# A four-layer decoder block on eight cores: maxima of half the heads beside exponentials of the others in the first cross attention, weights applied in four 32-column tiles, weight quantisation and convolutions placed anew

## The chip, the cores and the metric

The kernel runs on the 8 NeuronCores of one Trainium2 chip. Each core works on one of the 8 batch elements and never talks to another. The metric is the device time in microseconds (us) of the slowest core. Engines are named as the profile names them: PE (TensorE, matmuls), DVE (VectorE), ACT (ScalarE), POOL (GpSimd) and SP (SyncE, which only issues transfers here). A bank is one of the 8 PSUM banks of 128 x 512 fp32.

## The reference

The reference is a decoder of 4 layers on x (8, 128, 256): every layer is attention, cross attention and a feed-forward part, each on a layer norm of x and added to it. What this change touches is, in order: the first cross attention (L0x), the microscaled weights of the feed-forward part of layer 1 (L1F), the int8 weights of the cross attention of layer 1 (L1x), and the convolution of the last cross attention (L3x), whose input is the context alone.

```python
x = x + L0_attn(layernorm(x))
x = x + L0_xattn(layernorm(x), ctx, mask, mask, Wq, bq, Wk, bk, Wv, bv)   # L0x
x = x + L0_ffn(layernorm(x))                                             # L0F
x = x + L1_attn(...);  x = x + L1_xattn(...);  x = x + L1_ffn(...)       # L1, L1x, L1F
x = x + L2_attn(...);  x = x + L2_xattn(...);  x = x + L2_ffn(...)       # L2, L2x, L2F
x = x + L3_attn(...);  x = x + L3_xattn(ctx, ctx, layernorm(x), ssm, D); x = x + L3_ffn(...)

# L0x: 256 channels are the tokens, 128 tokens are the features, 16 heads of 8
q, k, v = (W @ t + b  for W, t in ((Wq, target), (Wk, source), (Wv, source)))   # [128, 256]
dot  = einsum('bhdt,bhds->bhts', q, k) / sqrt(8)
dot  = mask * dot - (1 - mask) * 1e6
amap = softmax(dot, axis=-1) * mask
out  = einsum('bhts,bhds->bhdt', amap, v)

# L1F: the weights go through _q_w, blocks of 32 along the last axis
q = round(x / scale) * scale, clipped, with scales from the exponents of block maxima
# L1x: q = _qdq(x) @ _qdq(wq).T ; out = _qdq(o) @ _qdq(wp).T     (int8 fake quantisation)
# L3x: kv[i, j, h, l] = ctx[h, i, l] * ctx[h, j, l], convolved along l with ssm[h], plus kv * D
```

## The kernel before

Everything is one straight program for each engine, written out by hand: `tensor_program`, `scalar_program`, `vector_program`, `gpsimd_program` and `sync_program`. An engine runs its program in the order of the text, and waits on semaphores. `inc(key)` marks an instruction, `w.wait_ge(*at(key))` waits for the mark. `take(b, *until)` in the PE program takes PSUM bank b, waiting first for the mark that its last holder gave. So nothing is reordered: a wait holds up all that stands behind it on its engine. `warm(bk, n)` issues n bf16 fillers of 512 columns, whose results nobody reads.

The stages follow one another (L0, L0x, L0F, L1, ...), tied by the layer norm: DVE takes statistics, POOL computes the root (`rstd_of`), DVE writes h, PE transposes it (`features`), ACT copies it (`hT_copy`).

**L0x.** PE projects q into banks (`QBANK`), and for accuracy ACT and DVE split q and k into a high and a low part that lie in 32-partition slots of `qR` and `kR`, one slot for each r in 0..3, 25 rows used. The four slots are four row tiles of the PE array. The scores are computed twice: rows first, in 4 groups g of 8 matmuls, of which DVE takes the maxima (L1175, 16 reductions of 128x512); PE transposes the negated maxima, ACT and DVE split them in two (L916, `max_lo` L1149); then the transposed scores (`scores(g)`, 8 groups of 4 matmuls) plus the maxima through `pick` (`less_max`), ACT exponentiates (L951, 16 of 128x512), and `weigh(g)` multiplies by the values. All 16 maxima come before the first exponential. `weigh` uses `v64`: for each head a 64-column stationary tile with 8 columns of values and 8 of ones, so that a matmul gives both the weighted values and the sums; 32 fp32 matmuls of 256 columns, all into bank 1. At its end ACT copies the sums (L933), DVE takes reciprocals and multiplies in four 32-row pieces (L1188).

**Side work.** It has no stage of its own. `mx_weight(i)`, i = 0..11, quantises a twelfth of the L1F weights: DVE computes (L1319 to L1326, four instructions of 128x512), POOL adds and subtracts (L1583, L1585), PE transposes (L678), ACT copies. `mx_blocks(n)`, run before i = 0, 4 and 8, takes block maxima of a third (L1298, four reductions and four small ones). `q8_weight(n)`, n = 0, 1, quantises an L1x weight (DVE L1226 to L1237, PE L596, ACT L1003). `conv_diagonal` (DVE L1447, 16 small instructions) and `conv(g)` (PE, 12 fp32 matmuls of 64 columns each, g = 0..3) prepare L3x; POOL writes their input `kv` (L1632). `l1x_kv` are the keys and values of L1x. In the kernel before, weights 0 to 4 are quantised by DVE during the exponentials of L0x, 5 and 6 after its norm, 7 to 9 before the maxima of L1, 10 and 11 after those of L1x.

## Time and profile before

| | us |
|---|---|
| median of 3 runs | 298.02 (297.92 to 298.77) |
| the profiled execution, device time | 298.08 |
| its slowest core (core 1), first to last instruction | 296.2 |
| core 0 | 290.3 |
| the other six cores | 290.0 to 294.0 |

On core 1 PE is busy for 259.9 us (88%), DVE for 175.6 (59%), ACT for 69.3 (23%), POOL for 68.0 (23%). The chain that ended last runs over PE for 53% of the span, over DVE for 24%, and 12% is issue. A busy share is an average over stages with different limits, and a PE that runs fillers counts as busy. All times below are of core 1 and count from its first instruction; the profiled execution's own time is 1.8 us above that core's span.

### The profile page before, as it was taken

The numbers are of one execution on the slowest core, as the hardware profiler recorded it, in microseconds if no ns is written. First come the engines' busy times: TensorE is split into PE (matmuls) and PEld (weight loads), VectorE is DVE, ScalarE is ACT, GpSimd is POOL, SyncE is SP. The second block draws the span as 40 slices with busy tenths as digits, with TensorE's granted clock in tenths as the row PEclk, the third lists the DMA queues.
The fourth block names the chain that finished last, engine by engine and source line by source line (L and its number), as shares of the span: only waits on it lengthen the run. The fifth ranks groups of instructions, "written<-read, shape, count | busy, mean of one in ns | idle before, by whom it ended". The sixth has DMA issues, their size and how long they took to land.

```text
span 296.2 us, 4214 instructions; the slowest of 8 cores (290.0 to 296.2 us)
## 1 busy us (share of the span) xinstructions
PE 259.9 (88%) x1738; PEld 194.6 (66%) x1738; DVE 175.6 (59%) x344; ACT 69.3 (23%) x154; POOL 68.0 (23%) x80
## 2 busy tenths in 40 slices
PE   6996799998987679879889988987999999699686
PEld 4873365665956377658458566855899986386265
DVE  1548899928549997358358926163254642647812
ACT  2125043433212140312132200402131202130021
POOL 5010036530944600006602300000004403000600
PEclk9968557999999959997598799798999999959999
DMA  6999994009946600400000000023000000000000
GB/s 130 271 213 336 337 341 155 2 0 315 385 155 219 199 0 3 124 2 1 0 0 2 0 0 2 0 53 162 0 2 2 1 0 2 0 2 0 0 0 18
DMA packets 7674, 25.44 MB, mean 86 GB/s; under 512 B 1748, under 2 KB 5076, under 8 KB 6246
## 3 DMA queue, kind: packets, MB, share of 16 engines
q1 hardware_dynamic: 7656, 25.18, 26.5%
q8 instruction: 13, 0.21, 0.3%
q14 instruction: 5, 0.04, 0.0%
HBM read 25.05 MB, written 0.13 MB: 85 GB/s over the span
## 4 chain that ended last, share of the span: by engine, by line
PE 53%; DVE 24%; issue 12%; POOL 4%; ACT 3%; DMA 2%; SPq 0%; POOLq 0%; DVEq 0%; ACTq 0%
PE bank L293 51%; DVE ng L1200 2%; DVE ng L1175 2%; DVE mxw L1321 2%; DMA w<-in_w 2%; POOL E L1570 2%; DVE mxw L1323 1%; DVE mxw L1319 1%; DVE o L1210 1%; POOL rstd L1578 1%; DVE mxl L1268 1%; DVE h L1118 1%; DVE mxw L1326 1%; PE bank L678 1%; DVE mxb L1298 1%
## 5 line engine op out<-in xcount | busy, mean ns | idle before, releaser
L293 PE MATMUL bank<-identb 128*128 128x512 bf16 x189 | 54.5, 428 | 1.8 <-DVE ng L1200 1.7
L1578 POOL TENSOR_TENSOR rstd<-ve,mhalf 128x1 f32<-128x1 f32 x12 | 6.6, 550 | 125.4 <-DVE ve L1114 125.3
L293 PEld LDWEIGHTS bank<-identb 128*128 128x128 bf16 x189 | 18.8, 107 | 22.6 <-issue 6.2
L1583 POOL TENSOR_TENSOR mxw<-mxw 128x512 f32<-128x512 f32 x13 | 18.6, 1434 | 63.8 <-DVE mxw L1326 52.9
L293 PE MATMUL bank<-hT,w 128*128 128x128 f32 x172 | 22.2, 290 | 3.2 <-ACT hT L894 1.8
L293 PEld LDWEIGHTS bank<-hT,w 128*128 128x128 f32 x172 | 21.1, 203 | 4.6 <-issue 2.4
L293 PE MATMUL bank<-nm,pick 64*128 64x128 f32 (+1 forms) x96 | 18.5, 353 | 4.7 <-DVE nm L1149 4.7
L293 PEld LDWEIGHTS bank<-nm,pick 64*128 64x128 f32 x96 | 16.4, 256 | 8.1 <-DVE nm L1149 7.4
L894 ACT COPY hT<-bank 128x128 f32<-128x128 f32 x22 | 4.8, 269 | 61.1 <-PE bank L314 61.1
L1200 DVE TENSOR_REDUCE ng<-bank 128x4 f32<-128x512 f32 x16 | 9.9, 682 | 14.6 <-PE bank L293 14.6
L293 PE MATMUL bank<-w2f,mxT 128*64 128x256 f32 x64 | 18.4, 441 | 0.0
L1210 DVE RECIPROCAL o<-bank 64x128 f32<-64x128 f32 x12 | 10.6, 922 | 11.5 <-PE bank L293 11.4
L1585 POOL TENSOR_TENSOR mxq<-mxw 128x512 bf16<-128x512 f32 x12 | 16.6, 1383 | 0.9
L293 PEld LDWEIGHTS bank<-mxraw 128*128 128x128 f32 x96 | 13.7, 223 | 1.1 <-ACT w0f L991 0.8
L293 PE MATMUL bank<-mxraw 128*128 128x64 f32 x96 | 13.8, 306 | 0.7 <-ACT w0f L991 0.7
L293 PEld LDWEIGHTS bank<-w2f,mxT 128*64 128x64 f32 x64 | 9.4, 157 | 6.3 <-issue 2.8
L1321 DVE TENSOR_TENSOR mxw<-mxraw,mxb 128x512 f32<-128x512 f32 x12 | 13.6, 1130 | 0.0
L1110 DVE BATCH_NORM_STATS2 stats<-bank 128x6 f32<-128x256 f32 x8 | 3.5, 432 | 16.2 <-PE bank L293 16.2
L293 PE MATMUL bank<-w1x,w2f 128*128 128x128 f32 x112 | 12.7, 275 | 0.0
L293 PEld LDWEIGHTS bank<-w1x,w2f 128*128 128x128 f32 x112 | 12.6, 192 | 0.0
L1323 DVE SCALAR_TENSOR_TENSOR mxw<-mxw,mxb 128x512 f32<-128x512 f32 x12 | 12.5, 1040 | 0.0
L962 ACT ACTIVATE E<-bank 128x512 f32<-128x512 f32 x16 | 8.9, 600 | 8.3 <-PE bank L293 8.3
(255 smaller groups left out, 461.8 us busy)
## 6 DMA issues: line engine op xcount, KB each, us to landing
w2f<-in_w2f SPq DMA_DIRECT2D x1, 4104.0 KB, 17.7
mxraw<-in_mx SPq DMA_DIRECT2D x3, 1024.0 KB, 21.0
w0f<-in_w0f SPq DMA_DIRECT2D x3, 1024.0 KB, 16.8
w<-in_t SPq DMA_DIRECT2D x3, 768.0 KB, 4.6
w<-in_w SPq DMA_DIRECT2D x1, 2048.0 KB, 27.9
w0f<-in_w2f SPq DMA_DIRECT2D x1, 2048.0 KB, 7.8
mxraw<-in_ssm SPq DMA_DIRECT2D x1, 2048.0 KB, 9.6
w<-in_w SPq DMA_DIRECT2D x4, 256.0 KB, 5.4
```

Source lines behind the costliest of these rows:

```text
L293: return e.matmul(out, lhsT, rhs, start=start, stop=stop, skip_group_check=True)
L894: e.copy(hT[:, c, :], psum[4 * c][:, 0:128]).then_inc(*inc("hT", L, c))
L962: e.activation(head_view(E[:, :], L, r), psum[4 + r][:, :].rearrange("p (a b w) -> p a b w", a=2, b=2), ACT.Exp, scale=0.25).then_inc(*inc ...
L1175: e.tensor_reduce(ng[:, o_:o_ + 5:4], psum[4 * (g % 2) + r][:, :].rearrange("p (c s) -> p c s", c=2), AX, ALU.max, negate=True).then_inc(* ...
L1200: e.tensor_reduce(head_view(ng[:, 0:16], L, r)[:, :, :, 0], psum[r][:, :].rearrange("p (a b w) -> p a b w", a=2, b=2), AX, ALU.max, negate ...
L1210: e.reciprocal(o[mine, c * 128:c * 128 + 128], u[other, c, :]).then_inc(*inc("rec", L, a, c))
L1321: e.tensor_tensor(u3, s3, hi, ALU.min).then_inc(*inc("mxu", *key, 1))
L1323: e.scalar_tensor_tensor(out=c3, in0=c3, scalar=kc, in1=a, op0=ALU.mult, op1=ALU.max).then_inc(*inc("mxu", *key, 2))
L1570: e.tensor_tensor(pd[:, s, :, :], y5[:, c, s, :, :], qv[:, s, :].unsqueeze(2).broadcast_to([128, 8, 8, 8]), ALU.mult).then_inc(*inc("pq", ...
L1578: e.tensor_tensor(rstd[:, :], ve[:, :], mhalf[:, :], ALU.pow).then_inc(*inc("rstd", L))
L1583: e.tensor_tensor(u, u, c, ALU.add).then_inc(*inc("mxp", *key))
L1585: e.tensor_tensor(dst, u, c, ALU.subtract).then_inc(*inc("mxo", *key))
```

## The change

1. **L0x, maxima and exponentials.** The heads are split by column pair cp. The groups of row scores now run cp first, and after the 8 maxima of the first half their own transposition and split (`turn_max(0)`, `max_hi0`, `max_lo0`, into an 8-row table for each half) the exponentials of that half begin; the maxima of the other half run beside them. `MAXB` and `EXPB` name the banks.
2. **L0x, weights on values.** `v64` gives way to `v32` (32 columns for each head, values only) and `ones32`. The output has four 32-row parts, one for each r: 64 fp32 matmuls of 32 x 256, in runs of four over r, into bank 3. The sums land in the rows of their values, so the copies of the sums go, and the division is one reciprocal and one multiplication on 128 rows.
3. **L0, L0x, keys.** The bias of the keys and the mask were one fp32 matmul with 2 rows each; now the mask is a bf16 matmul with 1 row, and the bias is added by ACT and DVE when they split k, in pieces of 256 columns.
4. **Side work.** DVE: block maxima 0 and weights 0, 1 after the maxima of L0x; 2, 3 after its norm; block maxima 1 after the gates of L0F; 4, 5, then 6 before the maxima of L1; `q8_weight(0)` and 7 after `max_lo` of L1; block maxima 2 and 8 before the maxima of L1x; `q8_weight(1)`, 9, 10 after; 11 in L1F; `conv_diagonal` from L1 to L2. PE, POOL and ACT follow; weights 2 and 3 are transposed between the gates and the down projection of L0F, 8 to 10 and `q8_weight(1)` before the output projection of L1x. The four convolutions go from L1F and L2x all into L2x, and the fillers ahead of L2x and L2F are cut from 7 to 1. POOL writes `kv` in L2.

```diff
-        TURN0 = {1: 0, 2: 1, 3: 2, 5: 3}
+        MAXB = [(0, 1, 2, 3), (4, 5, 6, 7), (0, 1, 2, 3), (0, 1, 2, 0)]
+        EXPB = [(5, 6, 7, 4), (5, 6, 7, 4), (1, 2, 5, 6), (7, 4, 0, 1)]
+        MXBANK = {1: 1, 2: 1, 3: 2, 4: 0}
-        FILL = {..., "L2x": 7, "L2F": 7, ...}
+        FILL = {..., "L2x": 1, "L2F": 1, ...}
...
# tensor_program, L0x
+                def turn_max(cp):
+                    bk = take(4 - 4 * cp, "maxlo0", cp)
+                    warm(bk, FILL_MAXIMA["L0x"])
+                    for r in range(4):
+                        w.wait_ge(*at("negmax0", 2 * cp + 1, r))
+                    for tc in range(2):
+                        o_ = tc * 16 + 8 * cp
+                        i = e.transpose(bk[0:8, tc * 128:tc * 128 + 128], ng[:, o_:o_ + 8], ident[:, :])
+                    i.then_inc(*inc("maxT0", cp))
+                def weigh(u):
+                    cp, s = u // 2, u % 2
...
                     for k in range(2):
                         for c in range(2):
-                            i = mm(psum[1][64 * cp:64 * cp + 64, c * 256:c * 256 + 256],
-                                   v64[:, (s * H + hd) * 64:(s * H + hd) * 64 + 64], E0[:, s, hd, :], ...)
+                            for r in range(4):
+                                hd, cc = 4 * r + 2 * cp + c, 2 * cp + c
+                                w.wait_ge(*at("exp0", u, r))
+                                lhsT = ones32[...] if k else v32[...]
+                                i = mm(psum[3][SLOT * r:SLOT * r + 32, k * 256:k * 256 + 256], lhsT, E0[:, s, hd, :], ...)
...
+                for g in range(3):
+                    most(g, range(4))
+                turn_max(0)
+                scores(0, range(3))
+                less_max(0, range(3))
...
+                take(3, "o", "L0x")
+                weigh(0)
+                turn_max(1)
+                scores(2, range(4))
+                less_max(2, range(4))
+                scores(3, range(3))
+                less_max(3, range(3))
+                weigh(1)
+                scores(3, (3,))
+                less_max(3, (3,))
+                weigh(2)
+                weigh(3)
...
# vector_program
-                w.wait_ge(*at("sums0", 3))
-                e.reciprocal(q8t[:, :], q8t[:, :]).then_inc(*inc("rec", "L0x", 3))
+                w.wait_ge(*at("pv0", 3))
+                e.reciprocal(q8t[:, :], psum[3][:, 256:512]).then_inc(*inc("rec", "L0x", 3))
...
-                for a in range(4):
-                    e.tensor_tensor(o[place(a), :], psum[1][place(a), ...], q8t[place(a), :], ALU.mult)
+                e.tensor_tensor(o[:, :], psum[3][:, 0:256], q8t[:, :], ALU.mult).then_inc(*inc("o", "L0x"))
...
             l0x()
-            for i in range(5):
+            mx_blocks(0)
+            for i in range(2):
                 mx_weight(i)
             l0x_out()
...
# scalar_program
-            l0x_sums(range(2, 4))
```

On PE in L0x, between the last maxima and the end of the weighing. `qR,kR` are the transposed scores, `kR,qR` the row scores, `nm,pick` the maxima, `w2f` the exponentials, `mxT` the values, `wpT` the ones, `mxq` a quantised weight, `identb` alone a filler. Before:

```order
L293 MATMUL bank<-nm,pick 128x256 x12
L293 MATMUL bank<-w2f,mxT 64x256 x4
L293 MATMUL bank<-qR,kR 128x256 x4
L293 MATMUL bank<-nm,pick 128x256 x4
L293 MATMUL bank<-w2f,mxT 64x256 x4
L293 MATMUL bank<-qR,kR 128x256 x4
L293 MATMUL bank<-nm,pick 128x256 x4
L678 MATMUL bank<-identb,mxq 128x128 x4
```

After:

```order
L287 MATMUL bank<-w2f,mxT 32x256 x8
L287 MATMUL bank<-w2f,wpT 32x256 x8
L287 MATMUL bank<-identb 128x512 x4
L436 MATMUL bank<-ident,ng 8x128 x2
L287 MATMUL bank<-qR,kR 128x256 x8
L287 MATMUL bank<-nm,pick 128x256 x8
L287 MATMUL bank<-qR,kR 128x256 x6
L287 MATMUL bank<-nm,pick 128x256 x6
```

The weighing has become runs of sixteen 32-column matmuls, the transposition of the second half's maxima stands between them, and the transposes of quantised weights have left.

On DVE, the end of L0x. `ng` are the maxima, `nm` their low parts, `mxb` the block maxima, `mxw` a weight being quantised. Before:

```order
L1162 SCALAR_TENSOR_TENSOR qR<-bank,l0b,E 128x256 x4
L1175 TENSOR_REDUCE ng<-bank 128x2 x16
L1149 TENSOR_TENSOR nm<-bank,nm 16x256
L1298 TENSOR_REDUCE mxb<-mxraw 128x16 x4
```

After:

```order
L1176 TENSOR_REDUCE ng<-bank 128x2 x2
L1166 SCALAR_TENSOR_TENSOR qR<-bank,l0b,E 128x256 x2
L1176 TENSOR_REDUCE ng<-bank 128x2 x7
L1181 TENSOR_TENSOR nm<-bank,nm 8x256
L1176 TENSOR_REDUCE ng<-bank 128x2 x7
L1181 TENSOR_TENSOR nm<-bank,nm 8x256
L1315 TENSOR_REDUCE mxb<-mxraw 128x16 x4
```

The low part of the first half's maxima stands after the ninth reduction, and the second one ahead of all side work.

## Rows read from the trace of the kernel before

**Rows 1.** All cores: span and mean granted clock of the slowest
```profile
core 1: 296.2 us, clock 0.885
```

**Rows 2.** Chain that ended last, L0x: start us, us, what
```profile
36.67 12.69 PE bank L293 x42
...
65.93 1.76 DVE q8t L1183
...
72.41 0.34 PE bank L314
```

**Rows 3.** Timeline of PE, L0 and L0x: start us, us, instruction, records (two a fp32 matmul)
```profile
12.36 2.43 PE L293 MATMUL bank<-tables 2*128 2x256 f32 x8
...
51.92 0.73 PE L293 MATMUL bank<-nm,pick 64*128 64x256 f32 x4
...
61.37 3.67 PE L293 MATMUL bank<-w2f,mxT 128*64 128x256 f32 x16
```

**Rows 4.** Windows of core 1: stretch, busy PE, PEld, DVE, ACT, POOL, granted clock, DMA, GB/s
```profile
28.00:36.00 8.00, 6.57 (x34) 2.88 (x38) 6.92 (x12) 0.19 (x1) 0.00 (x0) 0.50 0.98 331
...
160.00:170.00 10.00, 9.49 (x46) 6.80 (x47) 9.71 (x17) 1.40 (x3) 4.69 (x7) 0.66 0.00 0
```

**Rows 5.** Timeline of ACT, L0x: the first six exponentials
```profile
37.50 3.05 ACT L951 ACTIVATE w2f<-bank 128x512 f32<-128x512 f32 x6 [1.33 <-PE bank L293]
```

**Rows 6.** Timeline of PE, L0F and L1x: fp32 without tiles, then in four row tiles
```profile
73.35 7.38 PE L293 MATMUL bank<-hT,w0f 128*128 128x128 f32 x64 [0.51 <-ACT hT L894]
...
127.45 1.17 PE L293 MATMUL bank<-w,qT 16*128 16x128 f32 x32 [0.74 <-ACT qT L982]
```

**Rows 7.** Timeline of DVE, L0x: start us, us, instruction, idle before and its releaser
```profile
25.28 9.65 DVE L1175 TENSOR_REDUCE ng<-bank 128x2 f32<-128x512 f32 x16
...
36.65 2.46 DVE L1298 TENSOR_REDUCE mxb<-mxraw 128x16 f32<-128x512 f32 x4
...
39.82 0.42 DVE L1319 TENSOR_SCALAR mxw<-mxraw 128x512 int32<-128x512 int32 x1
...
41.95 0.42 DVE L1319 TENSOR_SCALAR mxw<-mxraw 128x512 int32<-128x512 int32 x1
...
46.25 0.41 DVE L1319 TENSOR_SCALAR mxw<-mxraw 128x512 int32<-128x512 int32 x1
...
68.17 1.78 DVE L1188 TENSOR_TENSOR o<-bank,q8t 32x256 f32<-32x256 f32 x4
```

**Rows 8.** Timeline of POOL, L0F: the last quantised weight there
```profile
80.41 1.26 POOL L1585 TENSOR_TENSOR mxq<-mxw 128x512 bf16<-128x512 f32 x1
```

**Rows 9.** Timeline of DVE, L1
```profile
86.16 0.54 DVE L1118 TENSOR_SCALAR h<-bank,mv,rstd 128x256 f32<-128x256 f32 x1 [0.67 <-POOL rstd L1578]
...
95.39 0.68 DVE L1195 COPY kT<-bank 128x512 f32<-128x512 f32 x1
...
102.35 0.67 DVE L1226 TENSOR_REDUCE q8s<-w1x 128x2 f32<-128x512 f32 x1
...
104.89 0.28 DVE L1149 TENSOR_TENSOR nm<-bank,nm 16x128 fp32r<-16x128 f32 x1
```

**Rows 10.** Timeline of PE, L1x: transposes of quantised weights
```profile
118.45 0.39 PE L678 MATMUL bank<-identb,mxq 128*128 128x128 bf16 x4
119.51 0.40 PE L678 MATMUL bank<-identb,mxq 128*128 128x128 bf16 x4 [0.68 <-ACT mxT L1012]
...
141.51 0.59 PE L678 MATMUL bank<-identb,mxq 128*128 128x128 bf16 x4 [1.52 <-POOL mxq L1585]
```

**Rows 11.** Timeline of DVE, L1F: the first gate
```profile
156.52 0.69 DVE L1331 TENSOR_TENSOR gated<-E,bank 128x512 f32<-128x512 f32 x1 [2.69 <-ACT E L999]
```

**Rows 12.** Timeline of PE, L1F and L2x
```profile
148.31 2.79 PE L293 MATMUL bank<-mxraw 128*128 128x64 f32 x24
...
202.34 0.33 PE L728 MATMUL bank<-ident,x 128*128 128x128 f32 x1 [0.81 <-ACT x L1068]
...
205.09 3.18 PE L293 MATMUL bank<-identb 128*128 128x512 bf16 x7
```

More of the change, by code:

```diff
@@ L146, in bias @@
             return row[:, at0 + o:at0 + (size if n is None else o + n)]
[L148 to L153 removed]
+        one, one128 = ones[64:65, :], ones[64:65, 0:128]
+        at24, masked = bias("at24").bitcast(BF), bias("masked").bitcast(BF)
         w0 = sb("w0", 2048 + 1152)
@@ L281, in build @@
         AFTER = {p: L for p, L in zip(STAGES, STAGES[1:])}
-        FILL = {"L0x": 4, "L0F": 8, "L1": 7, "L1x": 10, "L2": 7, "L2x": 7, "L2F": 7, "L3": 7, "L3q": 4, "L3x": 7, "L3F": 8}
+        FILL = {"L0x": 4, "L0F": 8, "L1": 7, "L1x": 10, "L2": 7, "L2x": 1, "L2F": 1, "L3": 7, "L3q": 4, "L3x": 7, "L3F": 8}
         FILL_MAXIMA = {"L0x": 4, "L1": 5, "L1x": 4, "L2": 4, "L3": 5}
@@ L457, in l0x @@
-                scores(0)
-                bk = take(0, "maxlo", "L0x")
-                warm(bk, FILL_MAXIMA["L0x"])
-                w.wait_ge(*at("negmax0", 3, 3))
-                for tc in range(2):
-                    i = e.transpose(bk[0:16, tc * 128:tc * 128 + 128], ng[:, tc * 16:tc * 16 + 16], ident[:, :])
-                i.then_inc(*inc("maxT", "L0x"))
-                scores(1)
-                scores(2)
-                for g in range(3):
-                    less_max(g)
-                take(1, "o", "L0x")
@@ L662, in l0f @@
                         i.then_inc(*inc("gate0", half, n))
+                for i in range(2, 4):
+                    mx_weight(i)
                 bk = residual("L0F", 3)
@@ L812, in l2f, with conv @@
                 i.then_inc(*inc("down", "L2F"))
-            def conv(g, heads=range(4)):
-                bk = psum[7] if heads[0] else take(7, "y", g)
+            def conv(g):
+                bk = take(7 - g % 2, "y", g)
                 w.wait_ge(*at("kv"))
                 w.wait_ge(*at("dT"))
-                for k in heads:
+                for k in range(4):
                     hd = 4 * g + k
@@ L911, in l0x_k @@
                 w.wait_ge(*at("l0xkz", n))
-                e.copy(high_k[:, n * 512:n * 512 + 512], psum[5 + n][:, :]).then_inc(*inc("l0xk1", n))
+                w.wait_ge(*at("load", "lows"))
+                for c in range(2 * n, 2 * n + 2):
+                    e.activation(high_k[:, c * 256:c * 256 + 256], psum[5 + n][:, c % 2 * 256:c % 2 * 256 + 256], ACT.Identity,
+                                 bias=l0b[:, 18 + c:19 + c], scale=lows[:, 1:2]).then_inc(*inc("l0xk1", n))
             def max_hi(L, n=128):
@@ L1025, in scalar_program @@
             v_copy("L1x", 6)
-            mx_weight(4)
+            for i in range(2):
+                mx_weight(i)
             hT_copy("L0F")
@@ L1066, in scalar_program @@
             x_copy("L2")
+            y_copy(0)
             w.wait_ge(*at("x2m"))
@@ L1511, in vector_program @@
             q8(h[:, :], "q")
+            mx_blocks(2)
+            mx_weight(8)
             maxima("L1x")
             max_lo("L1x")
-            for i in range(10, 12):
+            q8_weight(1)
+            for i in range(9, 11):
                 mx_weight(i)
@@ L1621, in gpsimd_program @@
             values_frame("L1")
-            for i in range(7, 10):
+            for i in range(4, 8):
                 mx_weight(i)
             rstd_of("L1x")
-            for i in range(10, 12):
+            for i in range(8, 11):
                 mx_weight(i)
+            rstd_of("L1F")
+            mx_weight(11)
+            w.wait_ge(*at("hqTz"))
+            mx_out(gq[:, 0:512], 1, 16, ("i", 0))
+            w.wait_ge(*at("vz", "L1x"))
+            w.wait_ge(*at("wdqT", 1))
+            values_frame("L2")
+            rstd_of("L2")
             w.wait_ge(*at("load", "ctxR"))
@@ L1898 @@
         own = dict(rows, sm=v["mask_Bx1x2048_fk1"][b, 0])
-        a["row"] = _np.stack([_np.concatenate([own[n] for n in ROW]), _np.zeros(ROWS, _np.float32)])
-        keys, mask = (slice(ROW[n][0], sum(ROW[n])) for n in ("l0xk", "sm"))
-        a["row"][1, keys] = own["l0xk"]
-        a["row"][0, keys] = _np.arange(512) % 32 == 24
-        a["row"][1, mask] = 1.0
+        a["row"] = _np.concatenate([own[n] for n in ROW])[None]
         maps.append({"in_" + k: _np.ascontiguousarray(t) for k, t in a.items()})
```

312 lines of the change are left out of this document (153 added, 159 removed).

## The prediction

> **What bounds the kernel now.** I read the spans of the cores first, then the chain of waits, then the timelines of PE and DVE stage by stage, with the granted clock beside them. The slowest core spans 296.2 us at a mean clock of 0.885 [rows 1]; the profiled execution took 298.08, so 1.9 us lie around the span, and it stands 0.06 above the median of 298.02. The sum below goes by 298.08.
>
> In the chain [rows 2] the reader is to see that L0x alternates between two engines that never help each other. DVE takes sixteen maxima without a gap (25.28 to 34.93) [rows 7], PE nearly idle; at 36.65 the maxima are split and PE starts the exponential part, which it holds alone until 65.0, when the last two groups of weighing end (61.37 plus 3.67) [rows 3]. ACT's exponentials run at 0.5 us each (3.05 for six) [rows 5], 8 us in all, and mostly wait. DVE spends PE's time on quantised weights and is not missed until 65.93, when the division starts [rows 2]. h for L0F is ready at 72.35, just ahead of its transposition at 72.41. So L0x is two serial halves of 11 and 28 us and a tail of 7. In the later stages PE and DVE alternate in short steps, and side work stands in the queues between them.
>
> Of the 28 us of PE, weighing is the larger part: 8 groups of 8 records, 0.23 us a record at full clock (3.67 for 16) [rows 3], 14.7 us; part of it ran at 1.2 GHz, since the granted clock was 0.50 from 28 to 36 us after a stretch of maxima in which PE had little to do [rows 4], and the chain shows 12.69 us for its first 42 records [rows 2].
>
> **Keys and mask.** The bias matmuls took 2.43 us for 8 records [rows 3]. Now they are four bf16 matmuls of 256 columns. Seven bf16 fillers of 512 columns took 3.18 us at the lower clock [rows 12], 0.45 each, so 0.11 for 256 columns at the higher one: 0.5 us, a gain of 1.9. k is split in four pieces instead of two, which costs ACT and DVE some 0.2 us each on the same path. I take -1.5 (bounds -1.9 and 0, if DVE's l0c is late instead).
>
> **The earlier start.** Eight maxima at 0.60 us (9.65 for 16) [rows 7] replace sixteen before the first exponential, the first two reductions start 1.2 us sooner as they no longer wait for the last two splits of q, and those two (0.9 us) fall among them: 24.1 + 4.8 + 0.9 = 29.8. Transposing, copying and the low part took 1.7 us (34.93 to 36.65) [rows 7]: 31.5, which is 5.1 earlier. DVE's next eight maxima run beside eight exponentials. PE has 16 additions of maxima (0.73 for 4, so 0.18 or less each at full clock, 0.24 from start to start at the lower) [rows 3] and 24 score matmuls there, about 7 us as an estimate at 1.2 GHz: 38.4.
>
> **The weighing in four tiles.** It is now 16 matmuls, 32 records, for each of 4 calls. The trace of before has no column tiles. Both ends: if tiles run one after another, a call is 32 x 0.23 = 7.4 us; if four run fully beside each other, 1.8. The nearest row is fp32 in four row tiles: 32 records in 1.17 us, 0.037 each, against 7.38 for 64, 0.115 each, without tiles, both of 128 columns [rows 6], 3.15 times the pace. I take that: 2.3 us a call, 9.2 in all against 14.7.
>
> The first call still falls in the slow clock or at its end: 38.4 + 3.3 = 41.7 (2.3 to 4.6). The second half's maxima need 1.7 us more, minus the part that overlaps, so their low part is done at 43.0, and with the 1.5 of the keys at 41.5.
>
> **Who is late next in L0x.** After 41.5 three engines run. ACT has 8 exponentials, 4 us, and one step of PE ahead of them: 46. PE has 14 scores and 16 additions, about 2.5 us, and three weighings, 6.9: 50.9. DVE must do the block maxima before the division, 3.2 us (36.65 to 39.82), weight 0, 2.1 (to 41.95), and weight 1 beside POOL's work on weight 0, 4.3 (to 46.25) [rows 7]: 51.1. So DVE ends last, with PE at its heels, and the division starts at 51.1 instead of 65.93: -14.8. In the tail the four 32-row multiplications of 1.78 us [rows 7] become one of about 0.5, and the multiplication by the mask may run slower beside POOL's work on weight 1, +0.5: -0.8. **L0x with L0: -15.6.** The values and keys of L1x, which PE does after the weighing, stay hidden beside the tail.
>
> **L0F and L1.** Weights 2 and 3 are now transposed before the down projection. The last quantised weight there left POOL at 81.67 (80.41 plus 1.26) [rows 8], the gates on PE ended at 80.7 [rows 6]; with the two transposes the down projection moves back by 1.4. Block maxima 1 fit while it runs. In L1 DVE used 8.7 us from h (86.70) to the copy of k (95.39) [rows 9]: weight 7, block maxima, weight 8. Now it is two weights, the first as before (3.3), the second beside POOL (4.3, as in rows 7): 7.6, -1.1. The maxima ended at 102.35, but the low part came at 104.89, behind an int8 weight [rows 9]; it now needs only its transposition and copy, about 1.0: -1.5. Sum: **-1.2** (-3 to +0.5).
>
> **L1x.** After L1, PE transposes three weights through one bank, each waiting for ACT's copy of the one before, 1.06 us apart (118.45, 119.51) [rows 10], where it had two, and one int8 weight less (-0.45): +0.6. After the maxima DVE has an int8 weight (2.5, the stretch 102.35 to 104.89) [rows 9] ahead of the same two weights, and PE waited for the last of these (at 141.51, idle 1.52 for POOL) [rows 10]. The output transposition is queued behind it, with DVE's next norm and all of L1F behind that: +2.5, and 0.5 for the int8 transposes. **+3.6** (+2 to +5).
>
> **L1F and L2.** Weight 11 takes DVE 2.1 us inside the 2.69 that it idled for ACT before the first gate [rows 11]; without that cover it would cost 2.1. POOL's part of it then overlaps DVE's small steps, +0.9. The convolutions leave this stage, where they were filling: the granted clock was 0.66 from 160 to 170 us even with them [rows 4]. Without them more of what follows may run at 1.2 GHz; nothing in before shows this stage without convolutions, so 0 to +4, and I take +1. The diagonal (DVE, L2) and kv (POOL, L2) stand where their engines waited. **+1.9.**
>
> **L2x.** Twelve convolution matmuls take 2.7 us (24 records, 2.79) [rows 12]. The stage had 12 and 14 fillers, now it has 48 and 2. That adds 8.1 us of PE and removes about 4.5 (seven fillers took 3.18 at the lower clock, seven half that) [rows 12]; roughly 1 us lands in PE's waits (0.81 before the transposed exponentials) [rows 12]. **+2.6** (+0.5 to +4).
>
> **Sum:** -15.6 - 1.2 + 3.6 + 1.9 + 2.6 = -8.7. 298.08 - 8.7 = **289.4**.
>
> **Rivals.** (a) *The column tiles run one after another.* Each weighing costs 7.4 instead of 2.3; PE is level with DVE at the division, so all of 4 x 5.1 = 20.4 counts: 309.8, slower than before. It decides from 2.3 + 8.7 / 4 = 4.5 us a call. For it: no column tile is shown. Against: row tiles of the same type go at 3.15 times the pace [rows 6].
>
> (b) *Two at a time.* Each fp32 matmul is two records on one tile; if the second holds up the next tile, only two records run together: 3.7 us a call, +1.4 x 4 = 5.6, 295.0. Against it the same row: 32 records in 1.17 us is more than two at a time. The Trainium skill, TensorE: Matmul & The Clock Gate, Part 3, says that matmuls start and end strictly in program order, by which records that are queued in pairs for one tile would give this case.
>
> (c) *The side work gives back more:* L1F and L2 at 1.2 GHz (+3 more), L2x or L1x at their upper ends (+1): 293.4. For it: PE idles more in L1F.
>
> (d) *L0x gives more and the rest takes less:* the first weighing already at 2.4 GHz, -1.4; L1F free of loss, -1.9; L2x +0.5 instead of +2.6: 284.0. For it: the exponential part is denser on PE than the maxima were.
>
> **How the numbers follow.** Forecast (286 to 292.5) 0.48; (a) 0.09; (b) 0.10; (c) 0.16; (d) 0.15; the rest, that the first half's exponentials don't start before the last maxima or something else holds them, 0.02, near 298. The range of 282 to 296 holds all but (a), that rest, and tails of (c) and (d), 0.15 to 0.18. A difference under 0.3% (0.9 us) can't be told from none. Faster 0.89, same 0.02, slower 0.09.
>
> **What would show it.** In the profile after: the first exponential near 31 us on a core that entered L0x as this one did; sixteen 32-column matmuls in about 2.3 us; the division near 51 us, released by DVE's own queue, not PE; h of L0F near 56.5; the low part of L1 directly behind its maxima; PE waiting for POOL's third weight in L1x about 3 us longer; the transposition in L2F behind the convolutions. The forecast is wrong if a weighing takes over 3 us, if the clock stays at 0.50 past 45 us, or if the stages from L0F to L2F take over 10 us more than before.

## The result, and the profile after

Measured on the same chip as the kernel before: 296.56 us (median of 20) against 298.41 (median of 20); the ratio is 0.993, with a 95% interval of 0.991 to 0.995. The forecast was 289.4 (282 to 296). The sign was right, the size was not: 8.7 us were expected and about 2 came. The slowest core of the profiled execution spans 294.8 us where it spanned 296.2 [rows 1]. Runs in which one die ran at a lower clock than the other are left out of the ratios, and below of the times too.

All cores of the profile after (span, mean granted clock), four of the eight:

```profile
core 0: 292.2 us, clock 0.883
core 1: 294.8 us, clock 0.873
...
core 6: 292.0 us, clock 0.883
core 7: 294.4 us, clock 0.878
```

All eight cores now lie between 290.5 and 294.8; before they lay between 290.0 and 296.2, so the slowest span fell by 1.4 and that of core 0 rose by 1.9 (290.3 before). The mean of the eight spans did not fall at all: 292.1 before, 292.6 after. In these two executions the gain is that of the slowest core alone. To see where the time went, the stages are told apart by DVE's writes of h (L1118 before, L1121 after). Stage L1x, say, lasts from the h that opens it to the h that opens L1F. Mean of the eight cores of each profiled execution, us, and under it how long the granted clock stood at 0.5 (1.2 GHz) in that stage, called its half-clock time below:

```
                 to L0x    L0x   L0F    L1   L1x   L1F    L2   L2x   L2F
before            18.84  49.43 14.22 33.49 30.04 22.98 25.69  6.98 38.86
after             17.63  41.05 15.86 33.56 34.06 25.70 24.74  8.44 39.92
change            -1.21  -8.38 +1.64 +0.07 +4.02 +2.72 -0.95 +1.46 +1.06
at 1.2 GHz before   3.8   14.9   0.0   8.1  11.1   5.5   2.1   1.2   2.2
at 1.2 GHz after    0.4   18.8   0.0  10.2  17.1  16.9   0.1   0.0   0.0
```

L0 and L0x give 9.6, all other stages take back 10 in the mean. The forecast was -15.6 and +6.9.

**L0x after.** The chain that ended last, core 1 (start us, us, what):

```profile
29.02 0.42 DVE nm L1181
29.44 0.04 issue
29.49 14.50 PE bank L287 x70
43.99 0.38 PE bank L436 x2
...
44.78 0.42 DVE nm L1181
45.21 0.04 issue
45.25 15.25 PE bank L287 x148
```

The first low part comes at 29.0 instead of 36.65 [rows 7], 7.6 us sooner, 1.8 of them from a sooner entry. Then PE has 14.5 us of its own work ahead of the transposition of the second half's maxima. PE in that piece and behind it:

```profile
38.53 1.93 PE L287 MATMUL bank<-w2f,mxT 128*32 128x256 f32 x16
40.23 1.93 PE L287 MATMUL bank<-w2f,wpT 128*32 128x256 f32 x16
42.10 1.89 PE L287 MATMUL bank<-identb 128*128 128x512 bf16 x4
43.78 0.57 PE L436 MATMUL bank<-ident,ng 128*8 128x128 f32 x2
...
52.09 1.07 PE L287 MATMUL bank<-w2f,mxT 128*32 128x256 f32 x16
52.97 1.05 PE L287 MATMUL bank<-w2f,wpT 128*32 128x256 f32 x16
```

and DVE beside it:

```profile
37.48 0.69 DVE L1176 TENSOR_REDUCE ng<-bank 128x2 f32<-128x512 f32 x1 [1.60 <-PE bank L287]
44.78 0.41 DVE L1181 TENSOR_TENSOR nm<-bank,nm 8x256 fp32r<-8x256 f32 x1 [6.60 <-ACT nm L949]
45.23 2.46 DVE L1315 TENSOR_REDUCE mxb<-mxraw 128x16 f32<-128x512 f32 x4
...
55.88 1.76 DVE L1202 RECIPROCAL q8t<-bank 128x256 f32<-128x256 f32 x1 [0.97 <-PE bank L287]
```

The maxima end at 38.17, and DVE idles 6.60 us, because the transposition (43.78) stands on PE behind the first weighing (38.53 to 42.1) and four fillers. The column tiles themselves are better than forecast: 32 records take 1.75 us at 2.4 GHz (52.09 to 53.84, where the next call starts). The first call, at 1.2 GHz, takes 3.6. The window of PE, PEld, DVE, ACT and POOL shows PE full and slow where it was less full before [rows 4]:

```profile
28.00:36.00 8.00, 7.78 (x35) 5.71 (x34) 4.61 (x8) 3.13 (x6) 0.00 (x0) 0.50 1.00 323
```

**L1 and L1x after.** POOL, DVE and PE of core 1 around the norm of L1x:

```profile
107.22 1.26 POOL L1605 TENSOR_TENSOR mxw<-mxw 128x512 f32<-128x512 f32 x1 [15.11 <-PE bank L686]
...
109.78 0.55 POOL L1600 TENSOR_TENSOR rstd<-ve,mhalf 128x1 f32<-128x1 f32 x1
```

```profile
110.36 0.54 DVE L1121 TENSOR_SCALAR h<-bank,mv,rstd 128x256 f32<-128x256 f32 x1 [2.58 <-POOL rstd L1600]
```

```profile
109.97 0.38 PE L686 MATMUL bank<-identb,mxq 128*128 128x128 bf16 x4 [1.76 <-POOL mxq L1607]
...
111.81 3.89 PE L287 MATMUL bank<-identb 128*128 128x512 bf16 x10
115.49 0.56 PE L308 MATMUL bank<-ident,q8t 128*128 128x128 f32 x2
```

This the forecast did not see. There are two buffers `mxq`, used in turn, so POOL's weight 7 may only be written when weight 5 has been read from the same one. PE transposes weight 5 behind L1's down projection, so POOL sits idle for 15.11 us and then does weight 7 just when DVE wants its square root, which is queued behind: DVE idles 2.58 instead of the 0.67 of every norm [rows 9]. PE waits for the same weight 7 in its turn, 1.76, and its ten fillers, now at 1.2 GHz (2.33 us before, on this core at 2.4 GHz), reach past the time (112.5) at which the features' source was ready. Before, weight 7 was made and transposed early in L1, and no later square root stood behind such a wait.

**L1x to L2x after.** PE waits 1.55 for POOL's third weight at 136.33, as [rows 10] had it at 141.51 with 1.52 for the second. In L1F DVE idles 1.62 for POOL's weight 11. In L2x the convolutions stand ahead of the features:

```profile
201.11 5.47 PE L287 MATMUL bank<-mxraw 128*128 128x64 f32 x48
206.42 0.38 PE L287 MATMUL bank<-identb 128*128 128x512 bf16 x1
206.63 0.38 PE L308 MATMUL bank<-ident,h 128*128 128x128 f32 x2
```

DVE began to write h at 203.38, and the features come 3.25 us later. Before, they came behind the fillers [rows 12], 2.17 us behind the start of h at 205.90:

```profile
208.07 0.41 PE L314 MATMUL bank<-ident,h 128*128 128x128 f32 x2
```

### The profile page after: what moved, and what is told of

It reads as the page before. It is cut to its first block, busy times and chain, and to the rows that moved or that the text cites. A ratio compares the mean times of both kernels' runs of the same rounds, so it can differ in the third digit from the quotient of the medians.

```text
span 294.8 us, 4302 instructions; the slowest of 8 cores (290.5 to 294.8 us)
## 1 busy us (share of the span) xinstructions
PE 250.9 (85%) x1784; PEld 189.1 (64%) x1784; DVE 170.8 (58%) x344; ACT 69.0 (23%) x153; POOL 68.2 (23%) x75
## 4 chain that ended last, share of the span: by engine, by line
PE 59%; DVE 18%; issue 12%; POOL 6%; ACT 2%; DMA 2%; SPq 0%; POOLq 0%; ACTq 0%; DVEq 0%
PE bank L287 56%; DVE ng L1217 2%; DMA w<-in_w 2%; DVE mxw L1336 2%; POOL E L1592 2%; POOL mxw L1605 1%; POOL mxq L1607 1%; DVE o L1227 1%; DVE mxw L1338 1%; DVE mxl L1285 1%; DVE mxw L1334 1%; DVE h L1121 1%; PE bank L686 1%; DVE ng L1176 1%; ACT hT L899 1%
## 5 line engine op out<-in xcount | busy, mean ns | idle before, releaser
L287 PE MATMUL bank<-identb 128*128 128x512 bf16 x173 | 51.8, 440 | 1.8 <-DVE ng L1217 1.8
L1605 POOL TENSOR_TENSOR mxw<-mxw 128x512 f32<-128x512 f32 x13 | 20.3, 1564 | 81.7 <-DVE mxw L1341 62.3
L287 PEld LDWEIGHTS bank<-identb 128*128 128x128 bf16 x173 | 17.5, 109 | 22.8 <-issue 8.5
L287 PE MATMUL bank<-hT,w 128*128 128x128 f32 x172 | 23.2, 299 | 2.9 <-ACT hT L899 1.8
L287 PE MATMUL bank<-nm,pick 64*128 64x128 f32 (+1 forms) x96 | 18.7, 348 | 3.7 <-DVE nm L1152 3.0
L1217 DVE TENSOR_REDUCE ng<-bank 128x4 f32<-128x512 f32 x16 | 9.9, 680 | 10.7 <-PE bank L287 10.7
L1113 DVE BATCH_NORM_STATS2 stats<-bank 128x6 f32<-128x256 f32 x8 | 3.5, 432 | 16.9 <-PE bank L287 16.9
L1176 DVE TENSOR_REDUCE ng<-bank 128x2 f32<-128x512 f32 x16 | 10.1, 682 | 4.8 <-PE bank L287 4.8
L287 PEld LDWEIGHTS bank<-w1x,w2f 128*128 128x128 f32 x112 | 12.6, 192 | 0.0
L1336 DVE TENSOR_TENSOR mxw<-mxraw,mxb 128x512 f32<-128x512 f32 x12 | 11.4, 950 | 0.0
L287 PEld LDWEIGHTS bank<-mxraw 128*128 128x128 f32 x96 | 11.1, 192 | 0.1
L686 PE MATMUL bank<-identb,mxq 128*128 128x128 bf16 x48 | 5.2, 248 | 7.0 <-POOL mxq L1607 5.7
L287 PE MATMUL bank<-mxraw 128*128 128x64 f32 x96 | 11.0, 273 | 0.0
L958 ACT ACTIVATE w2f<-bank 128x512 f32<-128x512 f32 x16 | 8.6, 608 | 9.7 <-PE bank L287 9.7
## 6 DMA issues: line engine op xcount, KB each, us to landing
mxraw<-in_mx SPq DMA_DIRECT2D x3, 1024.0 KB, 18.7
w0f<-in_w0f SPq DMA_DIRECT2D x3, 1024.0 KB, 12.6
```

What stands on the lines that cost most here:

```text
L287: return e.matmul(out, lhsT, rhs, start=start, stop=stop, skip_group_check=True)
L686: i_ = e.transpose(bb[:, to:to + 128], mxq[i % 2][:, q * 128:q * 128 + 128], identb[:, :])
L958: e.activation(E0[:, u % 2, hd:hd + 2, :], psum[EXPB[u][r]][:, :].rearrange("p (c t) -> p c t", c=2), ACT.Exp, scale=8 ** -0.5).then_inc(* ...
L1176: e.tensor_reduce(ng[:, o_:o_ + 2], psum[MAXB[g][r]][:, :].rearrange("p (c s) -> p c s", c=2), AX, ALU.max, negate=True).then_inc(*inc("ne ...
L1217: e.tensor_reduce(head_view(ng[:, 0:16], L, r)[:, :, :, 0], psum[r][:, :].rearrange("p (a b w) -> p a b w", a=2, b=2), AX, ALU.max, negate ...
L1336: e.tensor_tensor(u3, s3, hi, ALU.min).then_inc(*inc("mxu", *key, 1))
```

## The experiments

Ratios are to the kernel before on the same chip (the changed kernel: 0.993). Stage lengths are means of the eight cores, as in the table.

**PE's order in L0x.**

```diff
-                weigh(0)
                 turn_max(1)
+                weigh(0)
```

(and the second transposition loses its four fillers.)

> On PE the transposition of the second half's maxima stands ahead of the first weighing instead of behind it, without its four fillers. Theory 1 (DVE ends L0x where the clock rose early, as on core 0, where DVE ran without a gap from 43.37 to the division at 53.01 while the last weighing ended at 52.3): the second low part comes at about 39 instead of 42.92, and the division is then released by PE about 1 to 1.5 us earlier; kernel time 295.3. Theory 2 (PE alone sets the end of L0x): the division moves by the four fillers only, under 0.5 us, and the time stays at 296.2 to 296.6.

294.5 us, ratio 0.989 (0.985 to 0.993). L0x 37.73 instead of 41.05. DVE of core 0:

```profile
38.15 0.41 DVE L1181 TENSOR_TENSOR nm<-bank,nm 8x256 fp32r<-8x256 f32 x1 [1.37 <-ACT nm L949]
...
50.36 1.76 DVE L1202 RECIPROCAL q8t<-bank 128x256 f32<-128x256 f32 x1 [2.05 <-PE bank L287]
```

The low part comes 4.8 us sooner than in the changed kernel (42.92 on this core), the division 2.65 sooner (53.01), now released by PE; 0.5 of each is a sooner entry into L0x. Theory 1, with more than it asked for. The edit does two things at once: the fillers that went had taken 0.9 us on core 0 and 1.7 on core 1, and no run parts them from the order.

**The clock in L0x.**

```diff
                     banks = {r: take(MAXB[g][r], "negmax0", g, r) for r in rs}
+                    warm(banks[rs[0]], {1: 8, 2: 3}.get(g, 0))
```

> Eight fillers ahead of the second group of maxima and three ahead of the third, where PE idled 2.21 and 0.69 us just before the granted clock fell. Theory 1 (those gaps are what lowers the clock): the clock stays at 1.0 past 30 us, the first weighing takes 1.9 instead of 3.7 us, the additions of maxima half of their time, and the division comes 3 to 5 us earlier: 292 to 294. Theory 2 (the clock falls because of the whole stretch of short row-tiled matmuls): the half-clock stretch moves by a few us at most and the time is 296 to 297.5, since the fillers themselves take 0.5 us from PE.

296.0 us, ratio 0.994 (0.992 to 0.996): no difference from the changed kernel. The fillers did shorten the half-clock time of L0x, from 18.8 to 10.7 us, yet L0x became only 0.35 shorter. Core 0 shows both reasons:

```profile
22.80 2.95 PE L287 MATMUL bank<-identb 128*128 128x512 bf16 x8 [2.22 <-DVE qR L1167]
...
40.68 1.04 PE L287 MATMUL bank<-identb 128*128 128x512 bf16 x4
```

```profile
26.51 3.08 DVE L1177 TENSOR_REDUCE ng<-bank 128x2 f32<-128x512 f32 x5 [2.66 <-PE bank L287]
...
42.37 0.41 DVE L1182 TENSOR_TENSOR nm<-bank,nm 8x256 fp32r<-8x256 f32 x1 [5.52 <-ACT nm L950]
...
52.45 1.75 DVE L1203 RECIPROCAL q8t<-bank 128x256 f32<-128x256 f32 x1
```

The fillers hold the maxima up by 2.66, where DVE had no wait before, and the division is released by DVE's own queue, without a wait: what PE saves behind 42 us is hidden under DVE's work.

**Tiles in the order.** All matmuls of one column tile, then of the next:

```diff
-                    for k in range(2):
-                        for c in range(2):
-                            for r in range(4):
+                    for r in range(4):
+                        for k in range(2):
+                            for c in range(2):
```

> The sixteen matmuls of a weighing are ordered by column tile: all four of tile 0, then of tile 1, and so on, instead of round the four tiles. Nothing else changes. Theory 1 (four column tiles run beside each other only when neighbours in the order are on different tiles): a weighing takes up to 32 x 0.23 = 7.4 us at 2.4 GHz instead of 1.75, and the kernel loses about 3 x 5.6 + 3 = 15 to 20 us: 312 to 317. Theory 2 (the four queues of tiles run ahead of each other whatever the order): within 0.5 us of 296.6.

305.5 us, ratio 1.027 (1.022 to 1.032), L0x 49.23. Between the theories. On core 3, at 2.4 GHz, one call goes from 46.68 to 51.21, 4.53 us instead of 1.75. The ones of one tile (`wpT`) run there beside the values of the next (`mxT`), record by record; only the values of the first tile and the ones of the last run alone:

```profile
46.68 1.05 PE L287 MATMUL bank<-w2f,mxT 128*32 128x256 f32 x4
47.57 0.38 PE L287 MATMUL bank<-w2f,wpT 128*32 128x256 f32 x1
47.58 0.40 PE L287 MATMUL bank<-w2f,mxT 128*32 128x256 f32 x1
47.79 0.38 PE L287 MATMUL bank<-w2f,wpT 128*32 128x256 f32 x1
...
50.25 1.03 PE L287 MATMUL bank<-w2f,wpT 128*32 128x256 f32 x4
51.21 0.49 PE L287 MATMUL bank<-qR,kR 25*128 25x256 f32 x2
```

So the gain of the tiles is the order's: round the four tiles all four run, in tile order only the two at a seam. At the seam the next tile's first record starts at 47.58, ahead of the second of the four `wpT` records (47.79) that stand before it in the program.

**Overlap taken out.** All sixteen maxima first (PE: most(3, ...) and turn_max(1) ahead of scores(0); ACT: both copies ahead of the exponentials; DVE:)

```diff
-                most(2, (0,))
-                max_lo0(0)
-                most(2, range(1, 4))
+                most(2, range(4))
                 most(3, range(4))
+                max_lo0(0)
                 max_lo0(1)
```

> All sixteen maxima are taken ahead of the first exponential, as in the kernel before; column tiles and side work stay as changed. Theory 1 (the overlap is worth what the forecast said): the first exponential comes 6 to 7 us later and L0x gets 5 to 6 us longer: 302. Theory 2 (PE at half clock was the limit during the overlap, so little was gained by it): PE no longer shares its time with the maxima, and the time rises by 0 to 2 us: 297 to 298.5.

298.6 us, ratio 1.003 (1.000 to 1.005), L0x 42.65, 1.6 longer: theory 2 by the number. But this edit also brings the second transposition ahead of the weighing, so it mends one thing while it takes out another. Hence the repeat further down.

**Weight 5 off POOL's way.**

```diff
                 softmax_values("L1")
+                mx_weight(5)
                 down("L1", "l1o", ...)
...
             l1()
-            for i in range(5, 8):
+            for i in range(6, 8):
                 mx_weight(i)
```

(and weight 6 gets a bank of its own.)

> The transposes of weight 5 stand ahead of the down projection of L1 instead of behind it, so POOL's weight 7 no longer waits 15.11 us for them and the square root for L1x's norm isn't queued behind it. Theory 1 (that queue cost what DVE idled for it, 2.58 us less the 0.66 of every norm): L1 ends 1.9 us earlier and the time is 294.6 to 295. Theory 2 (L1x has to wait anyway for weight 7 on PE, idle 1.76 there): half of it is given back in L1x: 295.5 to 296.

291.3 to 292.1 us in four runs, ratio 0.981 (0.974 to 0.988). L1 31.83 instead of 33.56, L1x 31.44 instead of 34.06. POOL of core 3 no longer stands between DVE and its norm (in the changed kernel the statistics start there at 103.91, weight 7 at 104.18 and the square root only at 106.74):

```profile
102.72 1.26 POOL L1606 TENSOR_TENSOR mxw<-mxw 128x512 f32<-128x512 f32 x1 [11.55 <-PE bank L687]
...
107.18 0.55 POOL L1601 TENSOR_TENSOR rstd<-ve,mhalf 128x1 f32<-128x1 f32 x1 [1.86 <-DVE ve L1118]
```

More than theory 1 gave: L1 gains about what it said (1.7 of 1.9), and L1x 2.6 besides. Most of the 2.6 goes with the clock: L1x has 12.8 us at 1.2 GHz here and 17.1 in the changed kernel. In the kernel with both orders altered, further down, weight 5 is early too, and its one core with 17.1 us at 1.2 GHz in L1x took 33.09, only 1.0 less than the changed kernel's 34.06.

**Only the square root.** On POOL alone:

```diff
-            for i in range(4, 8):
+            for i in range(4, 7):
                 mx_weight(i)
             rstd_of("L1x")
-            for i in range(8, 11):
+            for i in range(7, 11):
```

> The changed kernel with one exchange on POOL: the square root for L1x's norm ahead of weight 7, which waits for PE; PE's own order stays. It tells apart what the early transposes of weight 5 gave (L1 1.7 and L1x 2.6 us shorter in the mean of the cores). Theory 1 (both came from DVE getting its square root early): L1 is 1.7 us shorter again and L1x 2 us or more: 292.5 to 293.5. Theory 2 (L1 gained by the square root, L1x by weight 7, for which PE then no longer waits ahead of L1x's fillers): L1 1.7 us shorter, L1x as in the changed kernel or up to 1.7 longer, since PE waits for POOL as before: 295 to 296.5.

298.6 us, ratio 1.000 (0.998 to 1.003): 2 us slower than the changed kernel. L1 31.68, as expected of both theories, but L1x 38.55 instead of 34.06. On PE of core 3:

```profile
110.03 0.38 PE L686 MATMUL bank<-identb,mxq 128*128 128x128 bf16 x4 [2.92 <-POOL mxq L1607]
...
112.39 4.45 PE L287 MATMUL bank<-identb 128*128 128x512 bf16 x10
116.64 0.63 PE L308 MATMUL bank<-ident,q8t 128*128 128x128 f32 x2
```

and on POOL:

```profile
106.77 0.55 POOL L1600 TENSOR_TENSOR rstd<-ve,mhalf 128x1 f32<-128x1 f32 x1 [15.76 <-DVE ve L1117]
107.28 1.26 POOL L1605 TENSOR_TENSOR mxw<-mxw 128x512 f32<-128x512 f32 x1
```

L1 is 1.9 shorter, but the features come 9.3 us behind h (107.35), against 5.3 in the changed kernel (107.32 and 112.62) and 2.5 with weight 5 early (107.77 and 110.30): weight 7 now stands behind a square root that waits for DVE, and starts at 107.28 instead of 104.18; PE waits longer for it (2.92), the fillers queued behind that wait take 4.45 (4.02 in the changed kernel, 2.33 with weight 5 early), and the half-clock time of L1x is 20.5 us, against 17.1 in the changed kernel and 12.8 with weight 5 early. So theory 2, and more than its 1.7: an early square root alone does not shorten L1x, where PE waits for weight 7. The edit is no clean test of the square root, since it makes weight 7 3.1 us later.

**L1x's order, and weight 11 in DVE's gap.**

```diff
             max_lo("L1x")
-            q8_weight(1)
-            for i in range(9, 11):
-                mx_weight(i)
+            mx_weight(9)
+            q8_weight(1)
+            mx_weight(10)
...
             q8(o[:, :], "o")
+            mx_weight(11)
             norm_sum("L1F")
```

(with weight 8 transposed ahead of the values' product, and POOL's weight 11 ahead of its square root.)

> In L1x the weights are made in the order 9, int8, 10 (int8 stood first), weight 8 is transposed ahead of the values' product, and weight 11 is made where DVE idled 6.57 us behind the last quantisation of L1x instead of in L1F. Theory 1 (PE's waits for POOL, 1.55, and for ACT's copies set the end of L1x, and L1F lost the 1.62 us that DVE idled for POOL's weight 11): L1x 2 to 2.5 us shorter, L1F 1.5 us shorter: 292.5 to 293.5. Theory 2 (at half clock PE's own work sets both stages): under 1 us: 295.6 to 296.6.

292.0 to 293.3 us in four runs, ratio 0.983 (0.976 to 0.990). L1F 1.6 shorter, L1x only 0.9, since the eight fillers behind the last weight took up what the order saved.

**Two convolutions back in L1F**, on top of that kernel:

```diff
                 for half in range(2):
+                    conv(half)
                     bk = take(5 + half, "gqT", half)
-                    warm(bk, 6)
...
+            conv_diagonal()
             norm_sum("L1F")
```

(the diagonal leaves L2 for this place, kv moves on POOL, and L2F has four fillers instead of one.)

> As the kernel with the new order of L1x, and two of the four convolutions stand in L1F again, in place of fillers, with the diagonal in DVE's idle time of L1x and kv ahead of POOL's half of the quantisation; the other two stay in L2x, the last in two pieces. Theory 1 (the convolutions' place costs in two ways: L2x has 8 us of PE more than it can hide, and L1F without them lets the clock fall for L2): 2 to 3 us less in L2x and L2F's head, half-clock time in L2 falls from 17 towards 6 us: 3 to 5 us below the kernel with the order alone. Theory 2 (kv beside DVE's small steps and the diagonal ahead of the norm cost as much as is won): within 1 us of it.

291.6 us, ratio 0.980 (0.975 to 0.986): the same within the intervals. (Where the expectation says L2 for the half-clock time, the stage is L1F by the table.) L2x and L2F became 3.7 shorter, L1x, L1F and L2 together 4.0 longer, mostly the diagonal in front of a norm. The half-clock time of L1F was 21.3 us, against 14.1 without them: two convolutions in the place of twelve fillers did not hold the clock there.

**Everything at once.** PE's order in L0x, the early fillers, weight 5 early, L1x's order with weight 11 in the gap, and the two convolutions:

> Everything at once: the transposition of the maxima ahead of the weighing, fillers in the first gaps, weight 5 early, the order of L1x, the convolutions in L1F. If the gains add up: 294.5 (turn first) less 1 to 2 for the clock in L0x now that DVE no longer ends last, less 1.5 for weight 5, 3 for L1x and L1F, 3 for the convolutions: 285 to 287. If PE at half clock takes back what the orders save: 289 to 291.

285.5 and 285.6 us, two runs and no interval: the lower of the two expectations, so the gains add up. Its trace asked for four more moves:

```diff
-                for i in range(9, 11):
-                    mx_weight(i)
+                mx_weight(9)
                 q8_weight(1)
                 out_features("L1x", q8t, ("q8", "o"))
                 w.wait_ge(*at("wqdT", 1))
                 down("L1x", "l1xo", ...)
+                mx_weight(10)
...
-            conv_diagonal()
             norm_sum("L1F")
...
             mx_out(gq[:, 0:256], 0, 8, ("h",))
+            conv_diagonal(0)
...
             l2x()
+            conv_diagonal(1)
```

(and four fillers instead of eight in the first gap of L0x.)

> As the kernel with everything at once, with four moves that its trace asks for: in L1x PE no longer waits 4.53 us for weight 10 ahead of the eight fillers and the output's transposition (weight 10 is transposed behind the down projection); the diagonal, 6.4 us that ended L1x on DVE, is cut in two halves for DVE's idle 2.91 and 2.53 us in L1F; four fillers instead of eight in the first gap. Theory 1 (these waits end the stage): L1x 3 us shorter, the rest the same, 282 to 283. Theory 2 (the diagonal in L1F delays the gate, which stands behind it): 284 to 286.

283.1 us, ratio **0.949** (0.946 to 0.952). L1x 27.86, 4.7 shorter, with 4.7 us at 1.2 GHz instead of 11.5; L1F 2.2 longer, so both theories hold, each in its stage. Without the early fillers:

> The kernel before this one in the list without the seven early fillers in L0x. Theory 1 (with DVE no longer last in L0x, PE's clock counts): the half-clock stretch in L0x grows from about 11 to 17 us and L0x gets 1 to 2 us longer. Theory 2 (fillers cost about what they give): within 0.5 us.

281.7 us, ratio 0.945 (0.940 to 0.950), the lowest of all, though its interval overlaps the one above: L0x 37.99 against 37.90, 17.1 us of it at 1.2 GHz against 13.7: theory 2, fillers give what they cost. On the kernel with fillers, 18 of them instead of 10 ahead of L1F's first transposition:

> The kernel with the four moves, and 18 instead of 10 bf16 fillers where PE waits 4.5 us for L1F's first quantisation. Theory 1 (PE's gap there is what lowers the clock for L1F and L2, and bf16 fillers keep it where fp32 convolutions did not): half-clock time up to L2 falls by 5 us or more and the time by 1 to 2 us. Theory 2 (the clock there is set by the small matmuls of the whole stage): the half-clock time stays and the time with it, within 0.5 us, or 0.5 us more where fillers at half clock overrun the gap.

283.6 us, ratio 0.955 (0.948 to 0.961), L1F 26.68 against 26.66, and 17.0 us at 1.2 GHz there against 17.9: theory 2. What lowers the clock in L1F stays open.

**The two orders alone.** PE's order in L0x (again without the four fillers) and weight 5 early, nothing else:

> The changed kernel with two orders on PE alone altered: the transposition of the second half's maxima ahead of the first weighing, and the transposes of weight 5 ahead of L1's down projection. Theory 1 (these two queues hold all that the forecast counted on and did not get): L0x about 37.7 us as with the first edit alone, L1x about 31.4 as with the second alone, together 3.4 plus 4.5 to 5.5 off the changed kernel: 288 to 290, where the forecast was. Theory 2 (both gave the same thing, an L1x at a higher clock, since the first edit had shortened L1 by 1.4 as well): only the larger of the two comes, 291 to 292.

286.6 us, a single run and no interval. So once more, beside the same kernel without the overlap:

> The kernel with the two orders altered once more, beside the one without overlap on the same chip, since only one of its runs was undisturbed (286.6). If that one stands: 286 to 287.5, and L1x near 31.5. If the two edits recover the same thing: 290 to 292.

286.8, 290.1 and 290.4 us, ratio **0.977** (0.974 to 0.980). L0x 37.50, L1 29.41, L1x 31.57, read from the fastest of the three. The three times by themselves are 0.963 to 0.975 of the 297.9 before, so the ratio is no overstatement. These two edits of PE's order bring the changed kernel to 2.3% below the one before, where the forecast had 2.9%; by the ratios the two parts, 0.4% and 1.2%, add up.

> The kernel with the two orders altered, and all sixteen maxima ahead of the first exponential, so that nothing overlaps. Theory 1 (once the second transposition no longer waits behind the weighing, the overlap is worth the 5.1 us that the forecast took for it): L0x is 4.5 to 5.5 us longer than with the two edits alone, 42.3 to 43, and the time 291 to 292. Theory 2 (the overlap is worth 1.6 us whatever the order, as the changed kernel without it showed): L0x 39 to 39.5, 288 to 288.5.

292.4 us, ratio 0.981 (0.978 to 0.983), L0x 41.09 against 37.50. The overlap is worth 3.6 us of L0x in the mean, between the theories. On cores with the same half-clock time in L0x, 17.1 us, it is 2.0: 39.8 on three cores here, 37.8 on seven there. The rest goes with the clock. What of it reaches the kernel's time is unclear: the ratios' intervals touch.

## Why the prediction was wrong

Measured values are means of the eight cores unless a core is named.

- **Keys and mask**, -1.5: -1.2 in the mean, -1.8 on core 1. The number came, but in part by luck. By core the change lies between -3.7 and +1.4, and the half-clock time ahead of L0x fell from 3.8 to 0.4 us, which the forecast did not count. On core 0, at 2.4 GHz both times, the matmuls went from 1.82 us to 0.53, 1.3 less, counted to the start of the next matmul (at 12.40 before, at 13.13 after). The lines of before and after:

```profile
10.58 1.89 PE L293 MATMUL bank<-tables 2*128 2x256 f32 x8
```

```profile
12.60 0.60 PE L287 MATMUL bank<-tables 1*128 1x256 bf16 x4
```

From their start to h it gained only 0.6 (5.81 and 5.20), and h came 1.4 later, since the matmuls started 2.0 later.
- **The column tiles**, 2.3 a call: 1.75. Right in kind, better in size, and rivals (a) and (b) are out: four tiles run at once. The Trainium skill, TensorE: Matmul & The Clock Gate, Part 3, has matmuls start and end strictly in program order. The trace does not bear this out for records on different column tiles: in the order by tile the next tile's first record starts at 47.58, ahead of one that stands before it in the program (47.79). The 1.75 shows the same: two records queued for one tile do not hold the next tile up, which is what rival (b) made of the rule. The measurement decides.
- **Who is late next in L0x**, division 14.8 earlier: this step failed, and most of the gap in L0x is here. The forecast put the second low part at 41.5 without asking what PE has queued ahead of its transposition. It came at 44.8 on core 1. The edit of PE's order, with the four fillers gone, shows the price of that: 3.3 us of L0x. What is left, 37.7 against the 35.3 that the forecast implies (49.43 - 14.1), lies in the first half. The overlap gave 3.6 where 5.1 was counted: PE, at 1.2 GHz until 44.2 on core 1, took 12.6 us from the low part to the end of the first weighing (29.5 to 42.1) where the forecast had 10.2 (31.5 to 41.7). The term that is short is the one of scores and additions, 9.0 us (29.49 to 38.53) where 7 were estimated; the weighing is near, 3.6 for 3.3. The forecast also called PE nearly idle beside the maxima, where rows 4 show it busy for 6.57 of 8 us, at 1.2 GHz. And the remainder goes with the clock: the one core of each kernel with the order mended that had 10.2 us at 1.2 GHz in L0x took 35.3 (35.29 and 35.32), what the forecast implies, and those with 17.1 took 37.6 to 38.5.
- **"So DVE ends last, with PE at its heels"**: true on core 0, where DVE had no gap, and not on core 1 (0.97 for PE). It was true only through the late low part: with the order mended PE ends last (2.05).
- **L0F and L1**, -1.2 (-3 to +0.5): +1.7. This step failed in sign, and in L1: L0F got 1.6 longer where 1.4 was counted, L1 stayed (+0.07) where -2.6 was. It counted DVE's weights and maxima, and these came as forecast: on core 1 the low part stands 15.7 us behind h, against 18.7 before, 3.0 less. But it did not follow POOL's queue, where the weight that waits for PE's transposes stands ahead of the square root. The edit of weight 5 gives back 1.7 in L1. The 1.0 that is left goes, as an estimate, with the clock: L1 had 10.2 us at 1.2 GHz instead of 8.1, and in the kernel with both orders altered 6.8 us more of it cost 3.3 (28.2 and 31.5), so 2.1 more would cost 1.0.
- **L1x**, +3.6: +4.0, but for other reasons than told. PE's wait for POOL was to grow by about 3 us and is 1.55, as long as before (1.52). Of the loss 2.6 goes with weight 5 early, 1.0 of it at the same clock. The nearness of the number is luck.
- **L1F and L2**, +1.9 (of these +1 for the clock): +1.8. Weight 11 in L1F cost 1.6 (the edit of L1x's order), where 0.9 was counted. Half-clock time in L1F grew from 5.5 to 16.9 us. That leaving convolutions did it is not shown: with two of them put back in place of fillers it was longer, 21.3 against 14.1.
- **L2x**, +2.6: +2.5 (L2x 1.5, and 1.1 in the head of L2F). Right.

So the terms after L1 sum to +8.3 against +8.1 forecast. The miss, 7.2 us (296.56 less 289.4), is in L0x (5.7 in the mean of the cores) and in L0F and L1 (2.9). In the mean it is larger than in the time, since the slowest core gained more than the others: it stood 4.1 above the mean of the spans before, and 2.2 after. Rival (b) had the nearest time, 295.0, for a reason that the 1.75 us refute, and (c) next, 293.4: the side work did cost more, but in L1, not in L1F and L2x as it had it. Of the forecast's own signs of being wrong one appeared, the first weighing at 3.6 us (over 3), though only at 1.2 GHz; two stood at their limits: the stages from L0F to L2F took 10.0 more in the mean (limit 10), and the clock stood at 0.50 until 44.2 on core 1 (limit 45).

## What to carry to other kernels

When work is moved, list for each moved step what stands behind it on its own queue and who waits for that, on the fourth and fifth engine too: both misses here were a short step (a transposition, a square root) behind a long or waiting one that was moved. No fillers that were added here paid: ahead of a wait they gave what they cost, and those that stand behind a wait start late and delay what was ready. An overlap can be worth less than its schedule says where the engine that both halves need is at its lower clock (2.0 to 3.6 us here for 5.1); put the other engine's next input first in that engine's order.

## What the runs showed of the hardware

- Four fp32 column tiles of 32, taken in turn, run fully beside each other: 32 records of 256 columns in 1.75 us, against 3.67 for 16 without the fourfold tiling [rows 3]. In tile order the same work takes 4.53, and a record can start ahead of one for another tile that stands before it in the program (47.58 and 47.79).
- The granted clock goes with whole stages, and the same program takes both ways in one execution; what decides between them is not shown. In the kernel with the two orders, L1 lasts 28.1 to 28.2 us on five cores, with 3.4 us at 1.2 GHz, and 31.5 on three, with 10.2. The subtraction of the maxima in L1 on core 0, and then on core 1:

```profile
85.37 2.13 PE L287 MATMUL bank<-nm,pick 64*128 64x128 f32 x16
...
87.87 3.73 PE L287 MATMUL bank<-E,w0f 128*128 128x128 f32 x32
```

```profile
88.09 3.67 PE L287 MATMUL bank<-nm,pick 64*128 64x128 f32 x16
...
92.52 5.39 PE L287 MATMUL bank<-E,w0f 128*128 128x128 f32 x32
```

- The square root first took 1.9 us out of L1 and lengthened L1x by 4.5, with weight 7 3.1 us later behind it and 3.4 us more at 1.2 GHz. What is moved behind a wait can cost more than the wait that was shortened.
